# A graph attention block on eight cores: a short chain for u's block 4, five loads of q, and float16 blocks and scalings of z dealt out anew

## The chip, the cores and the metric

One Trainium2 chip, all 8 cores; each core works on 16 of the 128 batches and they exchange nothing. The metric is the device time of the slowest core, in microseconds (us).

## What is computed

For each batch, x has 128 channels and 1024 positions. `wq` is 32x128; `adj` (128x128) stands for both wv and wt.

```python
h = relu(layernorm(x, axis=-1))
q = einsum('dc,bcn->bnd', wq, h)
energy = einsum('bnd,bdm->bnm', q, einsum('dc,bcn->bdn', wq, h))   # 1024 x 1024
attn = softmax(energy, axis=-1)
attn = attn / (1e-9 + attn.sum(axis=1, keepdims=True))             # columns too
v = einsum('dc,bcn->bdn', wv, h) + bv[None, :, None]
r = einsum('bdn,bnm->bdm', v, attn)
t = einsum('dc,bcn->bdn', wt, h - r) + bt[None, :, None]
t = batch_norm(t)                                                   # scale, shift per channel
out = x + h + relu(t)
```

## The kernel before

Positions are cut into 8 blocks of 128. For block k, `energies` makes 128 rows of energy in PSUM, `row_max` on VectorE finds their maximum, and `softmax` on ScalarE takes the exponential and its row sum. u is the hidden layer through wv and wt together, scaled by the inverse row sum; `attend(b, m)` sums u's eight blocks through the exponentials into z's block m, with the column sum as a 129th column, and `transform` adds the scaled z, turned, to wt times the hidden layer. Of the eight blocks of exponentials, five are split into a float16 part (hi) and a bfloat16 rest (lo), so that TensorE takes them in three 16-bit matmuls; three stay float32. u's blocks 0 to 4 are split the same way. All engines run a software pipeline: in step c, TensorE interleaves the energies of batch c with the attention of batch c-1 and the last z block and the second transform of batch c-2; the order in the loops sets what waits for what. q of the next batch goes through DRAM (`q_kept`) to be laid out four times over the partitions.

Of the kernel before, what the change touches and what calls it, by code (L numbers as in the profile page):

```python
# [41 lines left out]
def gnn_block(nc, x, first_weights, more_weights, out):  # L42
# [14 lines left out]
    with ExitStack() as ctx:  # L57
# [133 lines left out]
        down_done = sem("down_done")  # L191
# [11 lines left out]
        zt_done = sem("zt_done")  # L203
# [6 lines left out]
        ut_done = sem("ut_done")  # L210
        ut_hi_done = sem("ut_hi_done")
        ut_lo_done = sem("ut_lo_done")
        act_hi_done = sem("act_hi_done")
        pool_hi_done = sem("pool_hi_done")
# [48 lines left out]

        def hi_written(b, n):
            if n == 2:
                return pool_hi_done, b
            return act_hi_done, 4 * (b - 1) + (1, 2, None, 3, 4)[n]

        def lo_written(b, n):
            return pool_lo_done, SPLIT * (b - 1) + n + 1  # L270

# [23 lines left out]
        def _(sp):  # L295
# [8 lines left out]
            def move_q(b):  # L304
                kept = q_kept[b % 2]
                sp.wait_ge(split_done, b)
                if b >= 3:
                    sp.wait_ge(q_moved, 8 * 16 * (b - 2))
                sp.dma_start(kept.rearrange("j d a n -> (j d) a n"), q_parts[:, b % 2, :, :]).then_inc(q_stored, 16)
                if b >= 3:  # L310
                    sp.wait_ge(energy_done, T * (b - 1))
                sp.wait_ge(q_stored, 16 * b)
                for tile, parts in ((q_mov, (0, 0, 1, 1)), (q_sta, (0, 1, 0, 1))):
                    for group, part in enumerate(parts):
                        sp.dma_start(tile[group * D:(group + 1) * D, b % 2, :].rearrange("d (j n) -> d j n", j=4),
                                     kept[:, :, part, :].rearrange("j d n -> d j n")).then_inc(q_moved, 16)
# [32 lines left out]
        def _(pe):  # L349
            def energies(b, k):  # L350

                if b and k == 0:
                    pe.wait_ge(q_moved, 8 * 16 * b)
                elif k == 0:
                    pe.wait_ge(mov_done, 2)
                    pe.wait_ge(sta_done, 2)
                elif b == 0 and k == HB:
                    pe.wait_ge(sta_done, 4)
                if b or k >= 3:

                    pe.wait_ge(prob_done, T * b + k - (1 if b else 2))
                for g in range(2):
                    mm = pe.matmul(e_block(b, k)[:, halves(g)], q_sta[:, b % 2, k * P:(k + 1) * P],  # L363
                                   q_mov[:, b % 2, halves(g)], start=True, stop=True)
                mm.then_inc(energy_done, 1)

            def attend(b, m):

                if m % 2 == 0 and (m >= 4 or b > 0):

                    pe.wait_ge(zt_done, T * b + m - 2)
                elif m == 0:

                    pe.wait_ge(prob_done, T - 2)
                z, order = z_block(b, m), attend_order(b, m)
                first, last = order[0], order[-1]
                for n in order:
# [5 lines left out]
                    if split(b, n):  # L383
                        if m == 0 and n % HB == 0:
                            pe.wait_ge(ut_hi_done, PARTS * (b - 1) + n // HB + 1)
                            pe.wait_ge(ut_lo_done, PARTS * (b - 1) + n // HB + 1)
                        if m == 0:
                            pe.wait_ge(*lo_written(b, n))
                        hi, lo = prob_hi(b, n)[:, cols], prob_lo(b, n)[:, cols]
                        pe.matmul(z, hi, ut_hi[:, b % 2, n, :], start=(n == first), stop=False)  # L390
                        pe.matmul(z, hi, ut_lo[:, b % 2, n, :], start=False, stop=False)  # L391
                        mm = pe.matmul(z, lo, ut_hi[:, b % 2, n, :], start=False, stop=(n == last))  # L392
                    else:
                        mm = pe.matmul(z, prob_f32(b, n)[:, cols], ut[:, b % 2, n, :],  # L394
                                       start=(n == first), stop=(n == last))
# [57 lines left out]
            def add_zt(b, blocks, t):  # L453

                pe.wait_ge(zt_done, T * b + blocks[-1] + 1)
# [60 lines left out]
            for c in range(1, B):  # L516
                energies(c, 0)
                if has(c - 2):
                    attend(c - 2, T - 1)
                energies(c, 1)  # L520
                attend(c - 1, 0)
                attend(c - 1, 1)
                energies(c, 2)
                if has(c + 1):
                    project_q(c + 1)
                if has(c - 2):
                    transform(c - 2, 1)
# [4 lines left out]
                attend(c - 1, 3)  # L532
                energies(c, 5)
                attend(c - 1, 4)
                energies(c, 6)
                transform(c - 1, 0)
                project_u(c, 1)
                energies(c, 7)
                attend(c - 1, 5)
# [19 lines left out]
        def _(dve):  # L559
# [48 lines left out]

            def invert_rowsum(b, g):
                blocks = slice(g * HB, (g + 1) * HB)  # L610
                dve.wait_ge(prob_done, T * b + (g + 1) * HB)
                if b and g:

                    plain = rowsum[:, b % 2, SPLIT:T]
                    dve.tensor_scalar(plain, plain, 2.0 ** -SHIFT, None, ALU.mult).then_inc(down_done, 1)
                    dve.wait_ge(down_done, b)
                dve.reciprocal(ut[:, b % 2, blocks, P:W], rowsum[:, b % 2, blocks].rearrange("p (t a) -> p t a", a=1)  # L617
                               ).then_inc(inv_done, 1)
# [12 lines left out]
            def low_ut(b, g):  # L631
                blocks = split_half(g)
                dve.wait_ge(ut_hi_done, PARTS * (b - 1) + g + 1)
                dve.scalar_tensor_tensor(ut_lo[:, b % 2, blocks, :], ut[:, b % 2, blocks, :], 2.0 ** SHIFT,  # L634
                                         ut_hi[:, b % 2, blocks, :], ALU.mult, ALU.subtract).then_inc(ut_lo_done, 1)
# [104 lines left out]
            for c in range(1, B):  # L740
                if has(c + 2):
                    both_stats(c + 2)
                if has(c - 2):
                    invert_rowsum(c - 1, 1)
                    low_ut(c - 1, 0)
                row_max(c, 0)
                if has(c - 2):
                    low_ut(c - 1, 1)
                    invert_colsum(c - 2, T - 2)
                row_max(c, 1)  # L750
                row_max(c, 2)
                invert_colsum(c - 1, 0)
# [3 lines left out]
                if has(c + 2):  # L756
                    aggregate(c + 2)
# [4 lines left out]
                row_max(c, 5)  # L762
                row_max(c, 6)
                add_c(c, 1)
                row_max(c, 7)
                invert_colsum(c - 1, 4)
# [3 lines left out]
            low_ut(LAST, 0)  # L770
            low_ut(LAST, 1)
            invert_colsum(LAST - 1, T - 2)
            for m in range(0, T - 2, 2):
                invert_colsum(LAST, m)
            for j in range(2):
# [14 lines left out]
        def _(act):  # L790
# [23 lines left out]
            def high_ut(b, g):  # L814
                blocks = split_half(g)
                act.wait_ge(ut_done, 2 * b + g + 1)
                act.activation(ut_hi[:, b % 2, blocks, :], ut[:, b % 2, blocks, :], ACT.Copy,  # L817
                               scale=2.0 ** SHIFT).then_inc(ut_hi_done, 1)
# [31 lines left out]
            def scale_z(b, m):  # L850
# [5 lines left out]
                for j in range(2):  # L856
                    act.activation(zt[:, b % 2, m + j, :], zpsum[pair][:, j * W:j * W + P], ACT.Copy,  # L857
                                   scale=inv_den[:, pair, j, :]).then_inc(zt_done, 1)
# [28 lines left out]
            for c in range(1, B):  # L887
                if has(c + 1):
                    hidden_f32(c + 1)
                    hidden_high(c + 1)  # L890
                if has(c - 2):
                    high_ut(c - 1, 1)
                softmax(c, 0)
                if has(c - 2):
                    scale_z(c - 2, T - 2)
                high_prob(c, 0)
                softmax(c, 1)
                if has(c + 1):
                    high_q(c + 1)
                high_prob(c, 1)  # L900
                softmax(c, 2)
                if has(c - 2):
                    relu(c - 2, 1)
                softmax(c, 3)
                scale_z(c - 1, 0)
                high_prob(c, 3)
                softmax(c, 4)
                scale_z(c - 1, 2)
                softmax(c, 5)
                high_prob(c, 4)  # L910
                softmax(c, 6)
                relu(c - 1, 0)
                high_ut(c, 0)
                softmax(c, 7)
                scale_z(c - 1, 4)
# [5 lines left out]
            scale_z(LAST, 0)  # L921
            scale_z(LAST, 2)
            relu(LAST, 0)
            scale_z(LAST, T - 4)

            def last_scale(j):
# [3 lines left out]
                               scale=inv_den[:, pair, j, :]).then_inc(zt_done, 1)  # L930
# [14 lines left out]
        def _(pool):  # L945
# [34 lines left out]
            def scale_u(b, g):  # L980
# [3 lines left out]
                blocks = slice(g * HB, (g + 1) * HB)  # L984
                pool.tensor_tensor(ut[:, b % 2, blocks, 0:P], u_raw[:, blocks, :],  # L985
                                   ut[:, b % 2, blocks, P:W].to_broadcast([P, HB, P]), ALU.mult).then_inc(ut_done, 1)

            def high_prob(b, n):
                pool.wait_ge(prob_done, T * b + n + 1)
                pool.tensor_copy(prob_hi(b, n), wide[:, n, :]).then_inc(pool_hi_done, 1)  # L990
# [68 lines left out]
            for c in range(1, B):  # L1059
                if has(c - 2):  # L1060
                    scale_u(c - 1, 1)
                if has(c + 1):
                    low_hidden(c + 1)
                    add_hidden(c + 1)
                low_prob(c, 0)
                low_prob(c, 1)
                if has(c - 2):
                    finish(c - 2)
                high_prob(c, 2)
                low_prob(c, 2)  # L1070
                if has(c + 2):
                    layer_norm(c + 2)
# [4 lines left out]
            scale_u(LAST, 1)  # L1077
            finish(LAST - 1)
# [30 lines left out]
```

## Time and profile before

| | |
|---|---|
| time, median of 3 runs | 362.54 us (361.35 to 362.95) |
| profiled execution, its own time | 360.57 us |
| span of its slowest core | 358.8 us (cores: 356.4 to 358.8) |
| mean granted TensorE clock of the cores | 0.978 to 0.990 |
| busy share of the span | TensorE 94%, ScalarE 88%, GpSimd 84%, VectorE 80% |
| chain that ended last | TensorE 86%, VectorE 3%, DMA 3% |

The profile is of one execution on its slowest core. Matmuls overlap, so one that is listed with 0.22 us may follow the one before it after 0.06 us; idle time before an instruction is time in which its engine had nothing running.

### The profile page before, as it was taken

The page shows a single profiled execution, that of the slowest core. Times are in us where ns is not written, and L with a number is a line of the kernel's source. Part 1 is how long each engine was busy: PE and PEld are TensorE (multiplying, and loading weights), DVE is VectorE, ACT ScalarE, POOL GpSimd, SP SyncE. Part 2 cuts the span into 40 slices and gives each one's busy share as a digit, 9 for nine tenths or more (in the row PEclk, how much of TensorE's full clock was granted, in tenths as well). Part 3 has the DMA queues.
Part 4 walks back from the last instruction along what each step waited for, and adds up shares of the span by engine and source line. Part 5 has one row for each costly group of instructions (what it writes and reads, how often), then busy time and mean ns, then how long its engine had stood idle before and what let it go on. Part 6 is the DMA issues. An engine that isn't in the chain of part 4 may idle for free.

```text
span 358.8 us, 9541 instructions; the slowest of 8 cores (356.4 to 358.8 us)
## 1 busy us (share of the span) xinstructions
PE 337.8 (94%) x3729; PEld 284.5 (79%) x3729; DVE 287.8 (80%) x660; ACT 315.3 (88%) x563; POOL 299.9 (84%) x259
## 2 busy tenths in 40 slices
PE   6756999999999999999999999999999999999995
PEld 2234798878888887888889787888988787898994
DVE  2879788888988888888988888898988887878511
ACT  1676999999999999999999999999999999979623
POOL 2663998999998998999999998999999899969601
PEclk9987999999999999999999999999999999999999
DMA  3755864737568484747558474838656460413031
GB/s 83 285 91 160 133 151 99 138 116 153 143 110 203 73 214 70 146 126 138 166 85 226 74 146 124 154 126 124 184 83 170 69 126 2 101 34 55 8 61 58
DMA packets 29134, 43.11 MB, mean 120 GB/s; under 512 B 3232, under 2 KB 21024, under 8 KB 29088
## 3 DMA queue, kind: packets, MB, share of 16 engines
q0 software_dynamic: 4320, 15.73, 28.6%
q1 hardware_dynamic: 24624, 26.68, 25.5%
q8 instruction: 29, 0.48, 0.5%
q14 instruction: 17, 0.14, 0.2%
q10 hardware_dynamic: 144, 0.09, 0.1%
HBM read 16.40 MB, written 26.08 MB: 118 GB/s over the span
## 4 chain that ended last, share of the span: by engine, by line
PE 86%; DVE 3%; DMA 3%; POOL 2%; ACT 2%; issue 2%; SPq 1%; POOLq 0%; DVEq 0%
PE zpsums L394 25%; PE energy L363 14%; PE zpsums L390 10%; PE zpsums L392 9%; PE zpsums L391 9%; PE bank_a L457 4%; PE bank_a L449 2%; PE bank_b L439 2%; PE bank_b L440 2%; PE bank_b L441 2%; PE bank_a L450 2%; PE bank_a L451 2%; DMA q_sta<-q_kept 2%; DMA first_sb<-in_first 1%; PE bank_b L416 1%
## 5 line engine op out<-in xcount | busy, mean ns | idle before, releaser
L587 DVE TENSOR_SCALAR_CACHE_REDUCE energy<-energy,nbeta 128x1024 f32<-128x1024 f32 x126 | 161.6, 1283 | 21.7 <-PE energy L363 21.7
L994 POOL TENSOR_TENSOR prob_pair<-wide,prob_pair 128x1024 bf16<-128x1024 f32 x75 | 159.4, 2138 | 9.6 <-ACT prob_pair L812 6.8
L390 PE MATMUL zpsums<-ut_hi,prob_pair 128*128 128x129 f16 x595 | 108.9, 222 | 2.8 <-issue 2.7
L391 PE MATMUL zpsums<-ut_lo,prob_pair 128*128 128x129 bf16 x595 | 108.9, 219 | 0.0
L392 PE MATMUL zpsums<-ut_hi,prob_pair 128*128 128x129 f16 x595 | 108.9, 220 | 0.0
L394 PEld LDWEIGHTS zpsums<-ut,prob 128*128 128x128 f32 x762 | 100.5, 191 | 9.9
L394 PE MATMUL zpsums<-ut,prob 128*128 128x129 f32 x762 | 108.3, 277 | 0.0
L800 ACT ACTIVATE wide<-energy,nbias_up 128x1024 f32<-128x1024 f32 x75 | 83.5, 1113 | 7.1 <-DVE nbias_up L592 6.0
L363 PE MATMUL energy<-q_mov,q_sta 128*128 128x512 f16 x252 | 75.8, 384 | 6.8 <-ACT prob L800 2.8
L812 ACT ACTIVATE prob_pair<-wide 128x1024 f16<-128x1024 f32 x60 | 63.6, 1060 | 0.1
L390 PEld LDWEIGHTS zpsums<-ut_hi,prob_pair 128*128 128x128 f16 x595 | 57.9, 97 | 6.2 <-issue 4.5
L391 PEld LDWEIGHTS zpsums<-ut_lo,prob_pair 128*128 128x128 f16 x595 | 58.7, 99 | 3.0
L392 PEld LDWEIGHTS zpsums<-ut_hi,prob_pair 128*128 128x128 bf16 x595 | 57.5, 97 | 0.0
L800 ACT ACTIVATE prob<-energy,nbias 128x1024 f32<-128x1024 f32 x47 | 53.0, 1127 | 0.2
L985 POOL TENSOR_TENSOR ut<-u_raw,ut 128x512 f32<-128x512 f32 x32 | 38.9, 1216 | 7.9 <-DVE ut L617 7.9
L857 ACT ACTIVATE zt<-zpsums,inv_den 128x128 f32<-128x128 f32 x126 | 39.4, 371 | 6.8 <-DVE inv_den L607 6.8
L968 POOL TENSOR_TENSOR hid_lo<-hid,hid_hi 128x512 f16<-128x512 f32 x30 | 35.0, 1199 | 5.4 <-ACT hid_hi L806 4.5
L626 DVE SCALAR_TENSOR_TENSOR u_raw<-bank_b,kappa,c_scaled 128x512 f32<-128x512 f32 x32 | 24.0, 751 | 13.9 <-PE bank_b L441 13.9
L806 ACT ACTIVATE hid<-x_sb,norm 128x1024 f32<-128x1024 f32 (+1 forms) x17 | 20.7, 1221 | 9.2 <-POOL norm L961 9.2
L363 PEld LDWEIGHTS energy<-q_mov,q_sta 128*128 128x128 f16 x252 | 20.1, 98 | 10.8 <-DMA q_sta<-q_kept 4.2
L847 ACT ACTIVATE act_t<-bank_a,bias,t_scale 128x512 f32<-128x512 f32 x31 | 24.4, 788 | 4.3 <-PE bank_a L457 4.1
L634 DVE SCALAR_TENSOR_TENSOR ut_lo<-ut,ut_hi 128x516 bf16<-128x516 f32 (+1 forms) x30 | 25.3, 845 | 1.4 <-ACT ut_hi L817 1.3
(168 smaller groups left out, 518.4 us busy)
## 6 DMA issues: line engine op xcount, KB each, us to landing
x_sb<-in_x SPq DMA_DIRECT2D x15, 512.0 KB, 5.7
out_y<-x_sb SPq DMA_DIRECT2D x15, 512.0 KB, 6.5
out_y<-hid POOLq DMA_DIRECT2D x15, 512.0 KB, 5.7
out_y<-act_t POOLq DMA_DIRECT2D x15, 512.0 KB, 5.9
q_mov<-q_kept SPq DMA_DIRECT2D x60, 64.0 KB, 4.0
q_sta<-q_kept SPq DMA_DIRECT2D x60, 64.0 KB, 3.7
q_kept<-q_parts SPq DMA_DIRECT2D x15, 128.0 KB, 2.4
x_sb<-in_x SPq DMA_DIRECT2D x2, 256.0 KB, 5.1
```

Of the source, the lines that this page charges most:

```text
L363: mm = pe.matmul(e_block(b, k)[:, halves(g)], q_sta[:, b % 2, k * P:(k + 1) * P], q_mov[:, b % 2, halves(g)], start=True, stop=True)
L390: pe.matmul(z, hi, ut_hi[:, b % 2, n, :], start=(n == first), stop=False)
L391: pe.matmul(z, hi, ut_lo[:, b % 2, n, :], start=False, stop=False)
L392: mm = pe.matmul(z, lo, ut_hi[:, b % 2, n, :], start=False, stop=(n == last))
L394: mm = pe.matmul(z, prob_f32(b, n)[:, cols], ut[:, b % 2, n, :], start=(n == first), stop=(n == last))
L587: lowest = dve.tensor_scalar(e_block(b, k)[:, :], e_block(b, k)[:, :], nbeta[:, :], None, ALU.mult, ALU.min, accum_out=nbias[:, k:k + 1])
L800: act.activation(prob_f32(b, k), e_block(b, k)[:, :], ACT.Exp, bias=(nbias_up if split(b, k) else nbias)[:, k:k + 1], scale=-1.0, accum_ou ...
L812: act.activation(prob_hi(b, n), wide[:, n, :], ACT.Copy).then_inc(act_hi_done, 1)
L857: act.activation(zt[:, b % 2, m + j, :], zpsum[pair][:, j * W:j * W + P], ACT.Copy, scale=inv_den[:, pair, j, :]).then_inc(zt_done, 1)
L968: pool.tensor_tensor(hid_lo[:, s, halves(g)], hid[:, b % 2, halves(g)], hid_hi[:, s, halves(g)], ALU.subtract).then_inc(hid_lo_done, 1)
L985: pool.tensor_tensor(ut[:, b % 2, blocks, 0:P], u_raw[:, blocks, :], ut[:, b % 2, blocks, P:W].to_broadcast([P, HB, P]), ALU.mult).then_in ...
L994: pool.tensor_tensor(prob_lo(b, n), wide[:, n, :], prob_hi(b, n), ALU.subtract).then_inc(pool_lo_done, 1)
```

## The change

- The reciprocal of the row sum is multiplied by 2^15 afterwards, on VectorE, so that u itself carries that factor; `high_ut` and `low_ut` are then a plain copy and a plain subtraction. For the second half of u, GpSimd scales block 4 ahead of blocks 5 to 7, ScalarE makes its float16 part on a semaphore of its own, and GpSimd subtracts for the low part (before: VectorE).
- ScalarE makes all five float16 blocks of the exponentials (before: GpSimd made block 2).
- VectorE scales the pairs 0 and 4 of z, in one operation each; ScalarE keeps 2 and 6.
- q is loaded with five DMAs (before: eight).
- The order on TensorE, VectorE, ScalarE and GpSimd in the loop is another. The last z block of batch c-2 comes ahead of the first energy, q's projection behind the second transform, the first transform behind the last energy.

The number and the shapes of the matmuls stay the same. The diff:

```diff
@@ -260,14 +263,18 @@
             return prob_pair[:, b % 2, n, 1, :].bitcast(BF16)
 
 
-
         def hi_written(b, n):
-            if n == 2:
-                return pool_hi_done, b
-            return act_hi_done, 4 * (b - 1) + (1, 2, None, 3, 4)[n]
+            return act_hi_done, SPLIT * (b - 1) + n + 1
 
         def lo_written(b, n):
             return pool_lo_done, SPLIT * (b - 1) + n + 1
+
+
+        def zt_written(b, m):
+            by_dve, by_act = (0, 4), (2, 6)
+            if m in by_dve:
+                return dve_zt_done, len(by_dve) * b + by_dve.index(m) + 1
+            return act_zt_done, len(by_act) * b + by_act.index(m) + 1
 
         def halves(g):
             return slice(g * HALF, (g + 1) * HALF)
@@ -305,15 +312,20 @@
                 kept = q_kept[b % 2]
                 sp.wait_ge(split_done, b)
                 if b >= 3:
-                    sp.wait_ge(q_moved, 8 * 16 * (b - 2))
+                    sp.wait_ge(q_moved, 5 * 16 * (b - 2))
                 sp.dma_start(kept.rearrange("j d a n -> (j d) a n"), q_parts[:, b % 2, :, :]).then_inc(q_stored, 16)
                 if b >= 3:
                     sp.wait_ge(energy_done, T * (b - 1))
                 sp.wait_ge(q_stored, 16 * b)
-                for tile, parts in ((q_mov, (0, 0, 1, 1)), (q_sta, (0, 1, 0, 1))):
-                    for group, part in enumerate(parts):
-                        sp.dma_start(tile[group * D:(group + 1) * D, b % 2, :].rearrange("d (j n) -> d j n", j=4),
-                                     kept[:, :, part, :].rearrange("j d n -> d j n")).then_inc(q_moved, 16)
+                def load(rows, source):
+                    sp.dma_start(rows[:, b % 2, :].rearrange("d (j n) -> d j n", j=4), source).then_inc(q_moved, 16)
+
+                both = kept.rearrange("j d a n -> (d a) j n")
+                load(q_sta[0:2 * D], both)
+                load(q_mov[0:2 * D], both)
+                load(q_sta[2 * D:P], both)
+                for part in range(2):
+                    load(q_mov[2 * D + 1 - part:P:2], kept[:, :, part, :].rearrange("j d n -> d j n"))
 
             def copy_x(b):
                 sp.wait_ge(x_in[b % SLOTS], 16 * (b // SLOTS + 1))
@@ -350,7 +362,7 @@
             def energies(b, k):
 
                 if b and k == 0:
-                    pe.wait_ge(q_moved, 8 * 16 * b)
+                    pe.wait_ge(q_moved, 5 * 16 * b)
                 elif k == 0:
                     pe.wait_ge(mov_done, 2)
                     pe.wait_ge(sta_done, 2)
@@ -368,7 +380,7 @@
 
                 if m % 2 == 0 and (m >= 4 or b > 0):
 
-                    pe.wait_ge(zt_done, T * b + m - 2)
+                    pe.wait_ge(*(zt_written(b, m - 4) if m >= 4 else zt_written(b - 1, m + 4)))
                 elif m == 0:
 
                     pe.wait_ge(prob_done, T - 2)
@@ -383,7 +395,7 @@
                     if split(b, n):
                         if m == 0 and n % HB == 0:
                             pe.wait_ge(ut_hi_done, PARTS * (b - 1) + n // HB + 1)
-                            pe.wait_ge(ut_lo_done, PARTS * (b - 1) + n // HB + 1)
+                            pe.wait_ge(fifth_lo_done if n else ut_lo_done, b)
                         if m == 0:
                             pe.wait_ge(*lo_written(b, n))
                         hi, lo = prob_hi(b, n)[:, cols], prob_lo(b, n)[:, cols]
@@ -452,7 +464,11 @@
 
             def add_zt(b, blocks, t):
 
-                pe.wait_ge(zt_done, T * b + blocks[-1] + 1)
+                if blocks[0] < T - 2 or b < LAST:
+                    for m in blocks[0::2]:
+                        pe.wait_ge(*zt_written(b, m))
+                else:
+                    pe.wait_ge(last_zt_done, 2)
                 for j, m in enumerate(blocks):
                     mm = pe.matmul(t[:, j * P:(j + 1) * P], zt[:, b % 2, m, :], ident[:, :],
                                    start=False, stop=(m == blocks[-1]), is_transpose=True)
@@ -514,29 +530,29 @@
                 energies(0, k)
 
             for c in range(1, B):
-                energies(c, 0)
                 if has(c - 2):
                     attend(c - 2, T - 1)
+                energies(c, 0)
                 energies(c, 1)
                 attend(c - 1, 0)
                 attend(c - 1, 1)
                 energies(c, 2)
+                if has(c - 2):
+                    transform(c - 2, 1)
                 if has(c + 1):
                     project_q(c + 1)
-                if has(c - 2):
-                    transform(c - 2, 1)
                 energies(c, 3)
                 attend(c - 1, 2)
                 project_u(c, 0)
                 energies(c, 4)
                 attend(c - 1, 3)
+                project_u(c, 1)
                 energies(c, 5)
                 attend(c - 1, 4)
                 energies(c, 6)
+                attend(c - 1, 5)
+                energies(c, 7)
                 transform(c - 1, 0)
-                project_u(c, 1)
-                energies(c, 7)
-                attend(c - 1, 5)
                 attend(c - 1, 6)
 
 
@@ -606,16 +622,28 @@
                 dve.wait_ge(den_done, HB * b + m // 2 + 1)
                 dve.reciprocal(inv_den[:, pair, :, :], den[:, pair, :, :]).then_inc(inv_den_done, 1)
 
+            def scale_z(b, m):
+
+                pair = m // 2 % 2
+                dve.wait_ge(inv_den_done, HB * b + m // 2 + 1)
+                if b >= 2:
+                    dve.wait_ge(t_done, 2 * (b - 2) + 2)
+                z = zpsum[pair][:, 0:2 * W].rearrange("p (a w) -> p a w", w=W)[:, :, 0:P]
+                dve.tensor_tensor(zt[:, b % 2, m:m + 2, :], z, inv_den[:, pair, :, :].to_broadcast([P, 2, P]),
+                                  ALU.mult).then_inc(dve_zt_done, 1)
+
             def invert_rowsum(b, g):
                 blocks = slice(g * HB, (g + 1) * HB)
                 dve.wait_ge(prob_done, T * b + (g + 1) * HB)
-                if b and g:
-
-                    plain = rowsum[:, b % 2, SPLIT:T]
-                    dve.tensor_scalar(plain, plain, 2.0 ** -SHIFT, None, ALU.mult).then_inc(down_done, 1)
-                    dve.wait_ge(down_done, b)
-                dve.reciprocal(ut[:, b % 2, blocks, P:W], rowsum[:, b % 2, blocks].rearrange("p (t a) -> p t a", a=1)
-                               ).then_inc(inv_done, 1)
+                inverse = ut[:, b % 2, blocks, P:W]
+                sums = rowsum[:, b % 2, blocks].rearrange("p (t a) -> p t a", a=1)
+                if b == 0:
+                    dve.reciprocal(inverse, sums).then_inc(inv_done, 1)
+                else:
+
+                    dve.reciprocal(inverse, sums).then_inc(row_inv_done, 1)
+                    dve.wait_ge(row_inv_done, 2 * (b - 1) + g + 1)
+                    dve.tensor_scalar(inverse, inverse, 2.0 ** SHIFT, None, ALU.mult).then_inc(inv_done, 1)
 
             def add_c(b, g):
                 dve.wait_ge(u_done, 2 * b + g + 1)
@@ -628,11 +656,10 @@
                                          c_scaled[:, None, :].to_broadcast([P, HB, P]),
                                          ALU.mult, ALU.add).then_inc(u_raw_done, 1)
 
-            def low_ut(b, g):
-                blocks = split_half(g)
-                dve.wait_ge(ut_hi_done, PARTS * (b - 1) + g + 1)
-                dve.scalar_tensor_tensor(ut_lo[:, b % 2, blocks, :], ut[:, b % 2, blocks, :], 2.0 ** SHIFT,
-                                         ut_hi[:, b % 2, blocks, :], ALU.mult, ALU.subtract).then_inc(ut_lo_done, 1)
+            def low_ut(b):
+                dve.wait_ge(ut_hi_done, PARTS * (b - 1) + 1)
+                dve.tensor_tensor(ut_lo[:, b % 2, 0:HB, :], ut[:, b % 2, 0:HB, :], ut_hi[:, b % 2, 0:HB, :],
+                                  ALU.subtract).then_inc(ut_lo_done, 1)
 
             def limit_u():
                 dve.wait_ge(limit_ready, 1)
@@ -742,36 +769,37 @@
                     both_stats(c + 2)
                 if has(c - 2):
                     invert_rowsum(c - 1, 1)
-                    low_ut(c - 1, 0)
+                    low_ut(c - 1)
+                    invert_colsum(c - 2, T - 2)
                 row_max(c, 0)
-                if has(c - 2):
-                    low_ut(c - 1, 1)
-                    invert_colsum(c - 2, T - 2)
                 row_max(c, 1)
+                if has(c + 2):
+                    aggregate(c + 2)
+                invert_colsum(c - 1, 0)
                 row_max(c, 2)
-                invert_colsum(c - 1, 0)
+                scale_z(c - 1, 0)
                 if has(c + 1):
                     split_q(c + 1)
                 row_max(c, 3)
-                if has(c + 2):
-                    aggregate(c + 2)
                 add_c(c, 0)
                 row_max(c, 4)
                 invert_rowsum(c, 0)
                 invert_colsum(c - 1, 2)
                 row_max(c, 5)
+                add_c(c, 1)
                 row_max(c, 6)
-                add_c(c, 1)
+                invert_colsum(c - 1, 4)
                 row_max(c, 7)
-                invert_colsum(c - 1, 4)
+                scale_z(c - 1, 4)
 
 
             invert_rowsum(LAST, 1)
-            low_ut(LAST, 0)
-            low_ut(LAST, 1)
+            low_ut(LAST)
             invert_colsum(LAST - 1, T - 2)
             for m in range(0, T - 2, 2):
                 invert_colsum(LAST, m)
+                if m in (0, 4):
+                    scale_z(LAST, m)
             for j in range(2):
                 pair = (T - 2) // 2 % 2
                 dve.wait_ge(z_done, T * LAST + T - 1 + j)
@@ -813,9 +841,9 @@
 
             def high_ut(b, g):
                 blocks = split_half(g)
-                act.wait_ge(ut_done, 2 * b + g + 1)
-                act.activation(ut_hi[:, b % 2, blocks, :], ut[:, b % 2, blocks, :], ACT.Copy,
-                               scale=2.0 ** SHIFT).then_inc(ut_hi_done, 1)
+                act.wait_ge(*((fifth_ut_done, b) if g else (ut_done, 2 * b + 1)))
+                act.activation(ut_hi[:, b % 2, blocks, :], ut[:, b % 2, blocks, :],
+                               ACT.Copy).then_inc(ut_hi_done, 1)
 
             def hidden_f32(b):
                 act.wait_ge(norm_done, b + 1)
@@ -854,8 +882,9 @@
                 if m == 0 and b >= 2:
                     act.wait_ge(t_done, 2 * (b - 2) + 2)
                 for j in range(2):
-                    act.activation(zt[:, b % 2, m + j, :], zpsum[pair][:, j * W:j * W + P], ACT.Copy,
-                                   scale=inv_den[:, pair, j, :]).then_inc(zt_done, 1)
+                    ins = act.activation(zt[:, b % 2, m + j, :], zpsum[pair][:, j * W:j * W + P], ACT.Copy,
+                                         scale=inv_den[:, pair, j, :])
+                ins.then_inc(act_zt_done, 1)
 
 
             act.wait_ge(setup_pool, CONSTANTS_DONE)
@@ -887,47 +916,45 @@
             for c in range(1, B):
                 if has(c + 1):
                     hidden_f32(c + 1)
-                    hidden_high(c + 1)
                 if has(c - 2):
                     high_ut(c - 1, 1)
+                if has(c + 1):
+                    hidden_high(c + 1)
                 softmax(c, 0)
                 if has(c - 2):
                     scale_z(c - 2, T - 2)
+                softmax(c, 1)
                 high_prob(c, 0)
-                softmax(c, 1)
                 if has(c + 1):
                     high_q(c + 1)
+                softmax(c, 2)
                 high_prob(c, 1)
-                softmax(c, 2)
+                high_prob(c, 2)
+                softmax(c, 3)
                 if has(c - 2):
                     relu(c - 2, 1)
-                softmax(c, 3)
-                scale_z(c - 1, 0)
+                softmax(c, 4)
                 high_prob(c, 3)
-                softmax(c, 4)
+                softmax(c, 5)
                 scale_z(c - 1, 2)
-                softmax(c, 5)
                 high_prob(c, 4)
                 softmax(c, 6)
+                softmax(c, 7)
+                high_ut(c, 0)
                 relu(c - 1, 0)
-                high_ut(c, 0)
-                softmax(c, 7)
-                scale_z(c - 1, 4)
 
 
             high_ut(LAST, 1)
             scale_z(LAST - 1, T - 2)
             relu(LAST - 1, 1)
-            scale_z(LAST, 0)
             scale_z(LAST, 2)
             relu(LAST, 0)
-            scale_z(LAST, T - 4)
 
             def last_scale(j):
                 pair = (T - 2) // 2 % 2
                 act.wait_ge(inv_den_done, HB * LAST + HB + j)
                 act.activation(zt[:, LAST % 2, T - 2 + j, :], z_block(LAST, T - 2 + j)[:, 0:P], ACT.Copy,
-                               scale=inv_den[:, pair, j, :]).then_inc(zt_done, 1)
+                               scale=inv_den[:, pair, j, :]).then_inc(last_zt_done, 1)
 
             def last_relu(i):
                 bank, cols = last_t[i]
@@ -981,13 +1008,20 @@
 
                 pool.wait_ge(inv_done, 2 * b + g + 1)
                 pool.wait_ge(u_raw_done, 2 * b + g + 1)
-                blocks = slice(g * HB, (g + 1) * HB)
-                pool.tensor_tensor(ut[:, b % 2, blocks, 0:P], u_raw[:, blocks, :],
-                                   ut[:, b % 2, blocks, P:W].to_broadcast([P, HB, P]), ALU.mult).then_inc(ut_done, 1)
-
-            def high_prob(b, n):
-                pool.wait_ge(prob_done, T * b + n + 1)
-                pool.tensor_copy(prob_hi(b, n), wide[:, n, :]).then_inc(pool_hi_done, 1)
+                def scale(first, end):
+                    return pool.tensor_tensor(ut[:, b % 2, first:end, 0:P], u_raw[:, first:end, :],
+                                              ut[:, b % 2, first:end, P:W].to_broadcast([P, end - first, P]), ALU.mult)
+
+                if b and g:
+                    scale(HB, SPLIT).then_inc(fifth_ut_done, 1)
+                    scale(SPLIT, T).then_inc(ut_done, 1)
+                else:
+                    scale(g * HB, (g + 1) * HB).then_inc(ut_done, 1)
+
+            def low_fifth_ut(b):
+                pool.wait_ge(ut_hi_done, PARTS * b)
+                pool.tensor_tensor(ut_lo[:, b % 2, HB:SPLIT, :], ut[:, b % 2, HB:SPLIT, :], ut_hi[:, b % 2, HB:SPLIT, :],
+                                   ALU.subtract).then_inc(fifth_lo_done, 1)
 
             def low_prob(b, n):
                 pool.wait_ge(*hi_written(b, n))
@@ -1059,22 +1093,24 @@
             for c in range(1, B):
                 if has(c - 2):
                     scale_u(c - 1, 1)
+                    low_fifth_ut(c - 1)
                 if has(c + 1):
                     low_hidden(c + 1)
+                if has(c + 2):
+                    layer_norm(c + 2)
+                if has(c + 1):
                     add_hidden(c + 1)
                 low_prob(c, 0)
                 low_prob(c, 1)
+                low_prob(c, 2)
                 if has(c - 2):
                     finish(c - 2)
-                high_prob(c, 2)
-                low_prob(c, 2)
-                if has(c + 2):
-                    layer_norm(c + 2)
                 scale_u(c, 0)
                 low_prob(c, 3)
                 low_prob(c, 4)
 
             scale_u(LAST, 1)
+            low_fifth_ut(LAST)
             finish(LAST - 1)
             finish_last()
 
```

## Rows read from the trace of the kernel before

**Rows 1.** Windows of 20 us: busy us (instructions) per engine, clock, DMA share, GB/s.

```profile
146.00:166.00 20.00, 19.73 (x233) 17.02 (x231) 17.51 (x41) 19.33 (x35) 18.70 (x16) 1.00 0.65 140
166.00:186.00 20.00, 19.47 (x232) 16.76 (x231) 17.26 (x41) 19.18 (x34) 18.45 (x15) 1.00 0.60 140
```

**Rows 2.** Timeline: start us, us, engine, line, operation, tiles, count, [idle before, releaser].

```profile
39.42 0.60 PE L363 MATMUL energy<-q_mov,q_sta 128*128 128x512 f16 x2 [0.62 <-ACT wide L800]
...
198.35 1.15 DVE L634 SCALAR_TENSOR_TENSOR ut_lo<-ut,ut_hi 128x129 bf16<-128x129 f32 x1
...
199.61 0.22 PE L390 MATMUL zpsums<-ut_hi,prob_pair 128*128 128x129 f16 x1 [0.27 <-issue]
```

**Rows 3.** Groups in 181.7 to 202.3 us: busy us, mean ns of one, idle before.

```profile
L812 ACT ACTIVATE prob_pair<-wide 128x1024 f16<-128x1024 f32 x4 | 4.2, 1059 | 0.0
...
L857 ACT ACTIVATE zt<-zpsums,inv_den 128x128 f32<-128x128 f32 x8 | 2.5, 373 | 0.2 <-DVE inv_den L607 0.2
...
L990 POOL CAST prob_pair<-wide 128x1024 f16<-128x1024 f32 x1 | 1.3, 1323 | 0.0
```

More of the change, by code:

```diff
@@ L190, in gnn_block @@
         inv_done = sem("inv_done")
-        down_done = sem("down_done")
+        row_inv_done = sem("row_inv_done")
         u_raw_done = sem("u_raw_done")
@@ L202, in gnn_block @@
         relu_done = sem("relu_done")
-        zt_done = sem("zt_done")
+        last_zt_done = sem("last_zt_done")
+        act_zt_done = sem("act_zt_done")
+        dve_zt_done = sem("dve_zt_done")
         setup_act = sem("setup_act")
@@ L210, in gnn_block @@
         ut_done = sem("ut_done")
+        fifth_ut_done = sem("fifth_ut_done")
         ut_hi_done = sem("ut_hi_done")
         ut_lo_done = sem("ut_lo_done")
+        fifth_lo_done = sem("fifth_lo_done")
         act_hi_done = sem("act_hi_done")
-        pool_hi_done = sem("pool_hi_done")
         pool_lo_done = sem("pool_lo_done")
```

## The prediction

> TensorE bounds the kernel where the change acts. In the middle of the run every 20 us hold 19.73 us of its matmuls, its clock is granted in full, and one batch takes about 20 us; ScalarE follows with 19.33 us, so both are nearly full [rows 1]. The change leaves the matmuls as they are. What it can give back is the 0.27 us per 20 us in which TensorE stands still, and the 0.53 us in the one stretch that shows less.
>
> That 0.27 us is one wait per batch. The low part of u's block 4 (128x129) starts on VectorE at 198.35 us, behind a row maximum, and takes 1.15 us; the split blocks of TensorE resume at 199.61 us, after 0.27 us of idle time [rows 2]. The change scales block 4 first, makes its high part between the two hidden activations and its low part on GpSimd. I estimate that it is ready over 1 us earlier, so the wait goes: about 0.27 us in each of some 13 batches, 3.5 us. The wait on q in one batch goes as well, by shorter loads and a later use: 0.26 us more [rows 1]. In the second batch an energy waits 0.62 us for a softmax that stands behind a float16 block [rows 2]; the new order puts it ahead. Sum: 4.4 us.
>
> On ScalarE the fifth float16 block (1.06 us alone) replaces two pairs of z (0.61 us each in 8 scalings of 2.5 us), so its load stays the same [rows 3]. VectorE gains two scalings but loses the 1.15 us operation. GpSimd is relieved of the 1.32 us cast [rows 3]. I take 0.7 us off the sum for new waits.
>
> The strongest way to the other side: ScalarE, with under 0.7 us free per 20 us, now meets two energies in close succession after two passes over the hidden layer, and loses 0.5 us a batch to waits that TensorE must follow; the time is then about 366 us.
>
> I predict 358.8 us, range 356.8 to 362.3; faster by over 0.5% 0.62, within 0.5% 0.25, slower 0.13.

## The result: 380 us instead of 362 us

| | before | after |
|---|---|---|
| time, median of 4 runs | 362.11 us | 379.96 us (378.6 to 382.1) |
| ratio | | 1.0509 [1.0477, 1.054] |
| span of the cores of the profiled execution | 356.4 to 358.8 us | 368.1 to 380.4 us |

In some runs the cores of a die were granted a lower clock (in one, 0.84 on one die and 0.96 to 0.99 on the other) and took longer; the medians and ratios here and below leave such runs out.

The page of after, its span, busy times and the chain that ended last:

```profile
span 380.4 us, 9539 instructions; the slowest of 8 cores (368.1 to 380.4 us)
...
PE 342.2 (90%) x3729; PEld 286.7 (75%) x3729; DVE 313.7 (82%) x692; ACT 310.2 (82%) x514; POOL 296.1 (78%) x274
...
PE 38%; DMA 22%; DVE 14%; ACT 12%; SPq 5%; POOL 4%; issue 3%; POOLq 0%; ACTq 0%; DVEq 0%
```

TensorE makes up 38% of the chain instead of 86%: it no longer sets the pace alone. VectorE is busy for 26 us longer (313.7 against 287.8 us), although one of its costly operations went to GpSimd. The windows that answer to [rows 1], with the same columns:

```profile
66.00:86.00 20.00, 15.88 (x159) 13.51 (x161) 13.84 (x30) 13.94 (x24) 15.03 (x15) 0.91 0.55 110
...
146.00:166.00 20.00, 19.21 (x228) 16.75 (x227) 18.46 (x40) 18.19 (x32) 17.41 (x15) 1.00 0.51 100
166.00:186.00 20.00, 18.84 (x220) 15.89 (x218) 17.84 (x40) 18.22 (x30) 17.82 (x16) 1.00 0.60 128
```

In the middle TensorE stands still for about 1 us in 20, and ScalarE's load falls from 19.3 to 18.2 us: both wait. The list of waits of after (us in total, times, longest) says for what:

```profile
ACT prob L828 <- DVE energy L603: 23.1, 15, 1.9
...
PE energy L375 <- ACT prob L828: 14.7, 16, 3.3
...
PE energy L375 <- DMA q_mov<-q_kept: 9.6, 8, 3.5
...
ACT act_t L875 <- DMA out_y<-act_t: 5.9, 6, 1.3
```

There are two families. Once per batch ScalarE waits about 1.5 us for a row maximum. Beside that TensorE waits for q, and relu for the DMA that adds the batch before to the output; both are waits for a DMA.

**The row maximum.** The timeline of after around one of these waits (start us, us, engine, line):

```profile
194.59 6.62 POOL L1028 TENSOR_TENSOR prob_pair<-wide,prob_pair 128x1024 bf16<-128x1024 f32 x3
...
198.67 0.17 DVE L644 RECIPROCAL ut<-rowsum 128x4 f32<-128x4 f32 x1
...
198.87 2.38 DVE L646 TENSOR_SCALAR ut<-ut 128x4 f32<-128x4 f32 x1
...
201.49 1.27 DVE L603 TENSOR_SCALAR_CACHE_REDUCE energy<-energy,nbeta 128x1024 f32<-128x1024 f32 x1
...
202.85 1.11 ACT L828 ACTIVATE prob<-energy,nbias 128x1024 f32<-128x1024 f32 x1 [1.85 <-DVE energy L603]
```

The new multiplication by 2^15 of four numbers per partition takes 2.38 us; the reciprocal of the same four takes 0.17. It ends at 201.25 us, 0.04 us behind GpSimd's subtractions (201.21). The same holds for all 15 batches of this core: in the first half of u, where GpSimd is in its subtractions, the operation takes 1.72 to 2.60 us and ends 0.03 to 0.04 us behind one of them; in the second half, where GpSimd waits for VectorE's result and runs nothing, it takes 0.17 us each time. Its own line (min/median/max ns):

```profile
L646 DVE TENSOR_SCALAR ut<-ut x30: 171/948/2597, 44.2 to 358.4; 128x4 f32<-128x4 f32 x30
```

The Trainium skill, "SBUF — State Buffer", section "Who interferes with whom", says that VectorE and GpSimd share one pair of SBUF ports under an exclusive lock, that VectorE's `tensor_scalar` can need it, and that whoever comes second waits for the whole instruction of the other. These 30 durations agree. In five of the 15 long cases the wait went further: the subtraction under way had only 0.26 to 0.47 us left, yet the operation ended behind the next one, as in the lines above.

**The DMAs.** The timeline of before, and then of after, from the hidden layer's DMA (`out_y<-hid`) or q's store (`q_kept<-q_parts`) to relu:

```profile
183.87 0.32 SPq L309 DMA_DIRECT2D q_kept<-q_parts  x1
...
185.59 0.87 POOL L1000 DMA_DIRECT2D out_y<-act_t  x1
186.17 1.83 SPq L315 DMA_DIRECT2D q_mov<-q_kept  x4
...
192.94 0.80 ACT L847 ACTIVATE act_t<-bank_a,bias,t_scale 128x512 f32<-128x512 f32 x1
...
200.47 0.94 POOL L978 DMA_DIRECT2D out_y<-hid  x1
...
204.20 0.32 SPq L309 DMA_DIRECT2D q_kept<-q_parts  x1
```

```profile
193.93 0.94 POOL L1005 DMA_DIRECT2D out_y<-hid  x1 [0.20 <-issue]
...
194.70 0.32 SPq L316 DMA_DIRECT2D q_kept<-q_parts  x1
...
199.94 0.58 SPq L321 DMA_DIRECT2D q_sta<-q_kept  x1
...
200.86 1.21 POOL L1034 DMA_DIRECT2D out_y<-act_t  x1
...
203.26 0.97 SPq L344 DMA_DIRECT2D x_sb<-in_x  x1
...
209.13 0.78 ACT L875 ACTIVATE act_t<-bank_a,bias,t_scale 128x512 f32<-128x512 f32 x1 [0.90 <-DMA out_y<-act_t]
...
210.26 1.04 PE L375 MATMUL energy<-q_mov,q_sta 128*128 128x512 f16 x4 [1.34 <-DMA q_mov<-q_kept]
```

In these lines of before, the hidden layer's DMA (512 KB, added to what lies there) is issued 3.7 us ahead of q's store, and the result's DMA 1.7 us behind the store. After, the first comes 0.8 us ahead of the store, and the second 6.2 us behind it, among q's loads and 2.4 us ahead of the next x. The time from q's store to the first load was 1.8 to 3.6 us before and is 2.6 to 6.8 us after (without each kernel's first two stores), and a result's DMA lands after 7.2 us (median) instead of 5.9. In one batch TensorE waits 3.53 us for q; in that stretch (66 to 86 us, above) its granted clock averages 0.91, so for a part of it the clock was at the lower of its two levels (1.2 of 2.4 GHz).

### The profile page after: what moved, and what is told of

The parts are those of the page before. It is cut to its first block, busy times and chain, and to the rows that moved or that the text cites. A ratio compares the mean times of both kernels' runs of the same rounds, so it can differ in the third digit from the quotient of the medians.

```text
span 380.4 us, 9539 instructions; the slowest of 8 cores (368.1 to 380.4 us)
## 1 busy us (share of the span) xinstructions
PE 342.2 (90%) x3729; PEld 286.7 (75%) x3729; DVE 313.7 (82%) x692; ACT 310.2 (82%) x514; POOL 296.1 (78%) x274
## 4 chain that ended last, share of the span: by engine, by line
PE 38%; DMA 22%; DVE 14%; ACT 12%; SPq 5%; POOL 4%; issue 3%; POOLq 0%; ACTq 0%; DVEq 0%
DMA q_mov<-q_kept 12%; PE zpsums L406 11%; PE energy L375 7%; DMA q_kept<-q_parts 7%; SPq L321 5%; DVE energy L603 5%; ACT prob L828 4%; PE zpsums L402 4%; DVE ut L646 4%; PE zpsums L404 4%; PE zpsums L403 4%; DMA out_y<-act_t 2%; PE bank_a L473 2%; ACT wide L828 2%; ACT prob_pair L840 2%
## 5 line engine op out<-in xcount | busy, mean ns | idle before, releaser
L1028 POOL TENSOR_TENSOR prob_pair<-wide,prob_pair 128x1024 bf16<-128x1024 f32 x75 | 169.0, 2334 | 14.2 <-ACT prob_pair L840 14.2
L406 PE MATMUL zpsums<-ut,prob 128*128 128x129 f32 x762 | 110.0, 280 | 0.0
L375 PE MATMUL energy<-q_mov,q_sta 128*128 128x512 f16 x252 | 74.5, 389 | 26.5 <-ACT prob L828 14.7
L840 ACT ACTIVATE prob_pair<-wide 128x1024 f16<-128x1024 f32 x75 | 78.0, 1063 | 0.0
L828 ACT ACTIVATE prob<-energy,nbias 128x1024 f32<-128x1024 f32 x47 | 52.2, 1120 | 23.1 <-DVE energy L603 23.1
L1012 POOL TENSOR_TENSOR ut<-u_raw,ut 128x512 f32<-128x512 f32 (+2 forms) x47 | 49.2, 1060 | 10.2 <-DVE ut L646 7.2
L375 PEld LDWEIGHTS energy<-q_mov,q_sta 128*128 128x128 f16 x252 | 18.8, 99 | 40.4 <-DMA q_mov<-q_kept 15.5
L646 DVE TENSOR_SCALAR ut<-ut 128x4 f32<-128x4 f32 x30 | 34.3, 1144 | 1.0
L875 ACT ACTIVATE act_t<-bank_a,bias,t_scale 128x512 f32<-128x512 f32 x31 | 24.3, 785 | 11.4 <-DMA out_y<-act_t 5.9
L620 DVE TENSOR_SCALAR den<-zpsums,den_scale 128x2 f32<-128x2 f32 x63 | 13.4, 212 | 21.0 <-PE zpsums L404 18.3
```

The source lines that it names most:

```text
L646: dve.tensor_scalar(inverse, inverse, 2.0 ** SHIFT, None, ALU.mult).then_inc(inv_done, 1)
L828: act.activation(prob_f32(b, k), e_block(b, k)[:, :], ACT.Exp, bias=(nbias_up if split(b, k) else nbias)[:, k:k + 1], scale=-1.0, accum_ou ...
L840: act.activation(prob_hi(b, n), wide[:, n, :], ACT.Copy).then_inc(act_hi_done, 1)
L1012: return pool.tensor_tensor(ut[:, b % 2, first:end, 0:P], u_raw[:, first:end, :], ut[:, b % 2, first:end, P:W].to_broadcast([P, end - firs ...
L1028: pool.tensor_tensor(prob_lo(b, n), wide[:, n, :], prob_hi(b, n), ALU.subtract).then_inc(pool_lo_done, 1)
```

## The experiments

"Before" was run beside every group of them: 361.65, 361.66 and 360.96 us (medians of 7).

**e1_columns: the multiplication as four columns.** In the kernel after:

```diff
-dve.tensor_scalar(inverse, inverse, 2.0 ** SHIFT, None, ALU.mult).then_inc(inv_done, 1)
+if g:
+    dve.tensor_scalar(inverse, inverse, 2.0 ** SHIFT, None, ALU.mult).then_inc(inv_done, 1)
+else:
+    for j in range(HB):
+        column = ut[:, b % 2, j, P:W]
+        ins = dve.tensor_scalar(column, column, 2.0 ** SHIFT, None, ALU.mult)
+    ins.then_inc(inv_done, 1)
```

> The kernel after, with one thing altered: the multiplication by 2^15 of the first half's inverse row sums is four instructions of 128x1 instead of one of 128x4 (same values; in the trace after, every 128x1 TENSOR_SCALAR of VectorE takes 0.15 us, while the 128x4 one took 1.72 to 2.60 us in all 15 batches and ended 0.03 to 0.04 us behind a subtraction of GpSimd). Theory 1 (VectorE's 128x4 operation waits for GpSimd and holds back the row maximum of energy 5, and with it ScalarE and TensorE): the four take under 0.7 us together, ScalarE's wait of 1.5 us per batch for that row maximum goes, and the time falls to 364 to 370 us, the rest being the wait for q. Theory 2 (the new order brings the loss, above all q's store behind the DMA of the hidden layer): 376 to 381 us.

Measured: 377.5 to 382.5 us, median 382.0, ratio 1.051 [1.043, 1.059], so nothing won. Yet the wait that the columns were to remove is gone, as VectorE's group of them and the waits of the slowest core show:

```profile
L651 DVE TENSOR_SCALAR ut<-ut 128x1 f32<-128x1 f32 x60 | 5.0, 147 | 0.5
```

```profile
PE energy L375 <- DMA q_mov<-q_kept: 21.3, 11, 3.7
...
ACT act_t L881 <- DMA out_y<-act_t: 17.9, 10, 3.7
...
ACT prob L834 <- DVE energy L603: 2.3, 11, 0.7
```

60 columns take 5.0 us in all, and ScalarE's wait for the row maximum falls from 23.1 to 2.3 us. The two waits for DMAs have grown in its place, to 21.3 and 17.9 us (in the kernel after, 9.6 and 5.9). The time is about what theory 2 forecast, so theory 1 alone is refuted. But the columns did take away a wait, and whether the DMAs alone are the cause is left to the next runs. The second half of u keeps its 128x4 operation; here it meets GpSimd in some batches and then takes up to 1.1 us.

**e2_hidden_dma: the hidden layer's DMA ahead of the layer norm again.** In the kernel after:

```diff
-if has(c + 2):
-    layer_norm(c + 2)
 if has(c + 1):
     add_hidden(c + 1)
+if has(c + 2):
+    layer_norm(c + 2)
```

> The kernel after, with one thing altered: GpSimd issues the DMA that adds the hidden layer ahead of the layer norm again, as before the change. Theory 2 (q's store takes 4.3 to 6.8 us instead of 2.0 to 3.6 us since that DMA was issued about 1 us ahead of it, and TensorE waits 9.6 us for q): the store takes under 3.7 us again, TensorE's wait for q goes, and the time falls to 366 to 371 us. Theory 1 (VectorE's 128x4 operation is the cause): 376 to 380 us, since what TensorE no longer waits for q it waits for ScalarE.

Measured: ratio 1.046 [1.040, 1.051], 378.4 and 378.8 us. That lies where theory 1 put it. But the edit moved the DMA only to 2.1 to 4.1 us ahead of the store (mostly 2.2; 3.7 in the kernel before), and the first load still came up to 6.3 us behind the store, so what theory 2 forecast was not put to the test.

**e3_columns_hidden_dma: both edits.**

> The kernel after, with both: four instructions of 128x1 for the first half's multiplication, and the DMA of the hidden layer ahead of the layer norm. If these two are the whole loss, 357 to 362 us, as the prediction had it; if the order itself (ScalarE's and TensorE's new sequence) costs something too, 366 us or more.

Measured: 379.1 and 381.5 us. These two edits do not undo the loss, together or alone. The waits of core 0, the slowest one:

```profile
ACT act_t L881 <- DMA out_y<-act_t: 24.6, 12, 4.9
...
PE energy L375 <- DMA q_mov<-q_kept: 13.4, 9, 3.1
```

Relu's wait for the result's DMA is now the larger one.

**e4_multiply_alone: the multiplication in the old order.** In the kernel before (the float16 and low parts of u also lose their factor):

```diff
-if b and g:
-
-    plain = rowsum[:, b % 2, SPLIT:T]
-    dve.tensor_scalar(plain, plain, 2.0 ** -SHIFT, None, ALU.mult).then_inc(down_done, 1)
...
-dve.reciprocal(ut[:, b % 2, blocks, P:W], ...).then_inc(inv_done, 1)
+if b == 0:
+    dve.reciprocal(inverse, sums).then_inc(inv_done, 1)
+else:
+    dve.reciprocal(inverse, sums).then_inc(down_done, 1)
+    dve.wait_ge(down_done, 2 * (b - 1) + g + 1)
+    dve.tensor_scalar(inverse, inverse, 2.0 ** SHIFT, None, ALU.mult).then_inc(inv_done, 1)
```

> The kernel before, with one part of the change alone: the inverse row sums of both halves are multiplied by 2^15 with one 128x4 instruction of VectorE each, and the float16 and low parts of u are made without their factor; order, loads and shares of the engines are those of before. Theory 1: the first half's multiplication waits 1.0 to 2.1 us for GpSimd's operation in each batch, and the time rises to 370 to 382 us. Theory 2: it costs 0.2 us a batch on an engine with time to spare, 361 to 364 us.

Measured: median 382.3 us, ratio 1.055 [1.051, 1.059]; spans of the cores 377.4 to 380.8 us. The timeline, GpSimd's operation and the multiplication of two batches:

```profile
198.04 2.12 POOL L994 TENSOR_TENSOR prob_pair<-wide,prob_pair 128x1024 bf16<-128x1024 f32 x1
...
176.77 1.54 DVE L619 TENSOR_SCALAR ut<-ut 128x4 f32<-128x4 f32 x1
...
198.66 1.53 DVE L619 TENSOR_SCALAR ut<-ut 128x4 f32<-128x4 f32 x1
```

It ends with GpSimd's operation again (200.19 and 200.16 us). A batch now takes 21.89 us (198.66 less 176.77) instead of 20.33 (204.20 less 183.87 for q's store in before): 1.56 us more, about the whole length of the operation. In the chain that ended last the operation has 6% of the span. Theory 1 holds in the old order.

**e5_columns_dma_free: four columns, and the DMA chains relieved.** On top of e1_columns:

```diff
+    add_hidden(c + 1)
     low_hidden(c + 1)
 if has(c + 2):
     layer_norm(c + 2)
-if has(c + 1):
-    add_hidden(c + 1)
...
-pool.wait_ge(hid_done, 2 * b + 2)
+pool.wait_ge(hid_done, 2 * b + 1)
...
-act_t = sb("act_t", [P, 2, HALF])
+act_t = sb("act_t", [P, 2, 2, HALF])
...
-if b:
-    act.wait_ge(y_out[(b - 1) % SLOTS], 16 * ((b - 1) // SLOTS + 1))
+if b >= 2:
+    act.wait_ge(y_out[(b - 2) % SLOTS], 16 * ((b - 2) // SLOTS + 1))
```

> The kernel after, with the first half's multiplication as four 128x1 instructions, and with the DMA chains relieved: GpSimd issues the DMA of the hidden layer ahead of the low part of the hidden layer (as soon as its float32 form is there, some 5 us ahead of q's store instead of 1 us), and act_t has two buffers, so that relu waits for the result's DMA of two batches ago instead of one. With the four columns alone the time stayed at 382 us, while TensorE's waits for q rose from 4 to 10 us to 9 to 21 us a core and relu's waits for the result's DMA from 0 to 6 us to 5 to 18 us; q's store took 4 to 7 us behind the hidden layer's DMA. Theory 1 (two limits of the same size, VectorE's wait for GpSimd and the moved DMAs; either one alone holds the time near 380 us): with both taken away 357 to 365 us, waits for q under 4 us a core, none of relu for a DMA. Theory 2 (the rest of the new order, or the five loads, is slow too): 372 us or more.

Measured: median 358.1 us, ratio 0.990 [0.988, 0.993]. Waits, and one window of the slowest core:

```profile
PE energy L375 <- DMA q_mov<-q_kept: 4.5, 3, 3.7
...
ACT prob L834 <- DVE energy L603: 2.8, 14, 0.7
```

```profile
166.00:186.00 20.00, 20.00 (x238) 17.27 (x236) 18.13 (x46) 19.55 (x33) 18.55 (x17) 1.00 0.65 133
```

Relu waits for no DMA; TensorE is full again. The rest of the new order and the five loads are not slow: theory 2 falls.

**e6_dma_free: the same relief, but the 128x4 multiplication kept.**

> The kernel after, with the DMA chains relieved in the same way (hidden layer's DMA early, two buffers of act_t), but with the 128x4 multiplication as the change has it. Theory 1: VectorE's wait for GpSimd alone holds the time at 374 to 384 us in the new order as well, with ScalarE's waits of about 24 us for row maxima still there. If the DMAs are the one cause and the multiplication matters only in the old order: 357 to 365 us.

Measured: median 366.2 us, ratio 1.013 [1.011, 1.016]. The waits of the slowest core:

```profile
ACT prob L828 <- DVE energy L603: 19.2, 15, 1.7
PE energy L375 <- ACT prob L828: 6.9, 15, 0.8
```

The wait is there as expected, but the time lies between the two forecasts: in this order VectorE's wait alone costs 8.1 us (366.2 less 358.1), less than was forecast.

**e7_columns_hidden_early and e8_columns_two_buffers: one half of the relief each,** with the four columns.

> The kernel after with the four columns and the hidden layer's DMA ahead of the low part of the hidden layer, but act_t with one buffer: one half of the relief alone. If the collision of the hidden layer's DMA with q's store is the main one: q's store under 3.5 us, waits for q under 5 us a core, and 358 to 364 us. If relu's wait for the result's DMA is the main one: 370 to 384 us, with relu's waits of 10 to 20 us a core still there.

> The kernel after with the four columns and two buffers of act_t, but the hidden layer's DMA about 1 us ahead of q's store, as the change puts it: the other half alone. If the collision is the main one: 370 to 384 us, with waits for q of 9 to 20 us a core. If relu's wait is the main one: 358 to 364 us.

Measured: with the early DMA of the hidden layer alone 395.6 us, ratio 1.095 [1.093, 1.098], outside both forecasts; with two buffers alone ratio 1.028 [1.021, 1.034], about 371 us, which was the forecast for the collision at q's store as the main one. Waits of the slowest core of the first, and its DMA issues (us to landing):

```profile
ACT act_t L881 <- DMA out_y<-act_t: 32.6, 11, 3.8
...
PE zpsums L402 <- ACT ut_hi L851: 25.9, 11, 3.2
```

```profile
out_y<-act_t POOLq DMA_DIRECT2D x15, 512.0 KB, 8.6
...
q_kept<-q_parts SPq DMA_DIRECT2D x15, 128.0 KB, 1.7
```

q's store now lands in 1.7 us and TensorE's wait for q is 2.5 to 3.9 us a core, but relu waits for the result's DMA, which lands after 8.6 us. Behind relu in ScalarE's queue stands the float16 part of u's block 4, and there TensorE loses 25.9 us. So neither half does it alone, and neither is shown to be the larger one: the two buffers alone take off about 11 us (382.0 to 371), the early DMA another 13 us where the two buffers are there (371 to 358.1) and nothing where they are not.

Why the early DMA alone makes the time worse than none (395.6 against 382.0 us) the trace shows in part. In the order of time (start us, us), three transfers of 512 KB each:

```profile
188.17 0.52 SPq L344 DMA_DIRECT2D x_sb<-in_x  x1
188.73 0.43 SPq L332 DMA_DIRECT2D out_y<-x_sb  x1
188.94 0.91 POOL L1040 DMA_DIRECT2D out_y<-act_t  x1
```

The load of the next x and the copy of x to the output stand behind q's loads in one queue. Where q's store lands early they come early too, and in every batch that has them they are issued within 1.1 us of the result's DMA, before or behind it; with the four columns alone they are issued 1.3 to 4.8 us behind it, and it lands after 7.3 us. The granted clock is lower as well: 0.945 to 0.969, with the columns alone 0.959 to 0.986. What each of these costs was not measured.

## Why the prediction was wrong

The prediction was 358.8 us, from 362.5 us, because TensorE was nearly full and the change seemed to take away its last waits. The time became 379.96 us (ratio 1.051).

**The main cause is the DMAs that the new order moved: relieving them alone brings the time from 380.0 to 366.2 us. Behind them stands a second limit, a multiplication of four numbers on VectorE that waits for GpSimd; it is worth another 8.1 us.** Four kernels with the whole new order show both:

| | 128x4 multiplication | as four 128x1 columns |
|---|---|---|
| DMAs as the change has them | 380.0 us (the change) | 382.0 us |
| hidden layer's DMA early, relu's tile act_t with two buffers | 366.2 us | 358.1 us |

Relieving the DMAs gives 13.8 us with the multiplication left as one operation and 23.9 us with it as columns. VectorE's wait is worth 8.1 us where the DMAs are relieved and nothing where they are not. Only with both away does the time fall to 358.1 us, 1.0% under the kernel before.

**Right: TensorE's wait for u's block 4 goes.** TensorE's idle time ahead of the split blocks falls from 2.8 us to 0.6 us over the whole execution, so the term of 3.5 us was too large (2.2 us measured), but real; the second batch's wait of 0.62 us is gone too. With the two side effects removed the changed kernel takes 358.1 us, 0.7 us from the prediction. That kernel has a second buffer and an early DMA that the change does not have, and neither was tried in the kernel before, so this agreement supports the estimate of 4 us without proving it.

**Wrong: "VectorE gains two scalings but loses the 1.15 us operation".** This account put at nothing the multiplication by 2^15, which the diff adds to the first half of u. Where GpSimd is idle, those 128x4 numbers take 0.17 us. Beside GpSimd's subtractions of 2.1 us and more they take 1.72 to 2.60 us in every batch, and the operation ends with one of them. It stands right in front of a row maximum, so ScalarE waits 23.1 us in all. Put alone into the kernel before, with the old order, it costs about 20 us (382.3 us), 1.56 us per batch.

The kernel before showed the same thing in the operation that this one replaces, three row sums per partition ahead of the second half's reciprocal:

```profile
195.52 0.58 DVE L615 TENSOR_SCALAR rowsum<-rowsum 128x3 f32<-128x3 f32 x1
```

In 14 of 15 batches it ended 0.02 to 0.03 us behind the end of a GpSimd subtraction, after 0.21 to 1.03 us; in the last, with GpSimd idle, it took 0.17 us. The 1.15 us that the prediction took as the price of an operation on 128x129 elements was a like sign: it ends at 199.50 us, 0.15 us behind a GpSimd operation, while in the last two batches, with GpSimd idle, the same operation takes 0.29 us. The reader of that row should have asked why 129 elements take longer than 516 (0.67 us).

**Wrong: "the wait on q goes as well, by shorter loads and a later use".** The loads became five and their use later, but q's store became slower. The hidden layer's DMA is now issued 1.2 us ahead of it (median) instead of 3.7 us. From store to first load it takes up to 6.8 us instead of at most 3.6 (from the third store on), and TensorE waits 3.6 to 9.6 us a core for q (before: 0 to 4.7). The prediction costed the loads and did not look at what else the new order issues at that time; its 0.7 us for new waits of all kinds stand against 24.3 us that TensorE waits for softmaxes and q alone (14.7 and 9.6 us; before: 4.2 and 0.5) on the slowest core.

**Not seen at all: relu's wait.** act_t, which relu fills, has one buffer, and ScalarE may fill it only when the result of the batch before is out. The new order issues that DMA 5.8 to 6.2 us behind q's store instead of 1.7, so it runs among q's loads and close to the next x. As long as VectorE holds everything back this costs little (0 to 5.9 us a core); with the multiplication's wait removed it is 5 to 18 us. Two buffers alone, with the columns, bring the time from 382.0 to about 371 us.

**The way to the other side** was foreseen as ScalarE losing 0.5 us a batch to two energies in close succession, 366 us. ScalarE does lose time, but three times as much (1.5 us a batch), to VectorE, and in front of a later energy. The new sequence of energies itself costs nothing that can be seen: with both causes removed TensorE is busy for 20.00 of 20 us in the window from 166 to 186 us.

**Open:** whether GpSimd's place for the result's DMA in the old order would do as much as a second buffer was not tried. Putting the hidden layer's DMA ahead of the layer norm again, its old neighbour, brought 378.6 us by itself; it then lay mostly 2.2 us ahead of the store, and not 3.7. The early DMA without the second buffer even cost 14 us more than the columns alone (395.6 against 382.0 us). There the load of the next x and the copy of x to the output are issued within 1.1 us of the result's DMA, which then lands after 8.6 us instead of 7.3; that this is the whole reason is not shown.

## What to carry to other kernels

Price a small operation on VectorE by the slowest row of its kind in the trace, and where that row is longer than its size explains, look at what GpSimd runs at that moment: here four numbers per partition cost up to the length of a whole GpSimd operation, and they stood in front of work that others wait for. When a change moves the issue of a DMA, draw up for one batch which transfers are then under way together and who needs the next one to land, before and after. And when a removed wait changes nothing, look for where it went in the list of waits before calling it harmless: here the wait on VectorE went, the waits for DMAs grew in its place, and the time stayed near 380 us until those were relieved too.

## What the runs showed of the hardware

The same multiplication of 128x4 numbers took 0.17 us with GpSimd idle and up to 2.60 us beside it; as four instructions of 128x1 it took 0.14 to 0.16 us each in all 60 cases (0.34 us for the four), though from 60 us on each of these groups of four ran in the middle of GpSimd's subtractions. All 15 long ones ended 0.03 to 0.04 us behind the end of a GpSimd operation. A store of 128 KB landed in 1.7 us (median) where the 512 KB DMA ahead of it was issued 5 to 8 us earlier, and in 4.5 us (median) in the changed kernel, where that was mostly 0.7 to 1.8 us; there it took 5.2 to 6.7 us in the five batches with 0.7 to 0.8 us between the two, and 3.3 us in the one with 3.5 us. The 512 KB DMA of the result landed after 5.9 us (median) in the kernel before, where two other transfers of 512 KB were issued 4.7 us or more behind it, and after 8.6 us where they were issued within 1.1 us of it.
